# Attention by groups inside the turning of the weights, ScalarE's work placed between whole pairs, and the flag converted behind the keep

**Profile.** One profiled execution on the slowest core, in us unless ns is written; L12 is line 12 of the kernel. 1 busy time (PEld: TensorE's weight loads), 2 busy tenths in 40 slices (PEclk: granted clock), 3 DMA queues, 4 the chain that ended last, 5 costly groups with the idle time before them and its releaser, 6 DMA issues.

```text
span 3164.8 us, 60753 instructions
## 1 busy us (share of the span) xinstructions
PE 2661.7 (84%) x19762; PEld 1946.6 (62%) x19762; DVE 2386.8 (75%) x5879; ACT 1878.4 (59%) x1867; POOL 559.8 (18%) x1159
## 2 busy tenths in 40 slices
PE   4588888888886378989888989888499998999899
PEld 2266666666664145555555555555388887888788
DVE  5688888888875688788888888877777776776555
ACT  4687877778772677777877777873322222333333
POOL 0433333333320112222122222121000000000000
PEclk9799999999987689999999999999799999999999
DMA  4223232232312012222222222234333333544564
GB/s 159 87 92 133 90 122 102 98 126 89 132 71 89 7 48 70 66 75 80 69 80 69 72 69 80 69 80 135 109 118 115 122 118 119 173 162 162 184 213 165
DMA packets 205124, 333.56 MB, mean 105 GB/s; under 512 B 93680, under 2 KB 151792, under 8 KB 205040
## 3 DMA queue, kind: packets, MB, share of 16 engines
q1 hardware_dynamic: 205040, 332.51, 32.0%
HBM read 240.84 MB, written 60.95 MB: 95 GB/s over the span
## 4 chain that ended last, share of the span: by engine, by line
PE 35%; issue 35%; POOLq 8%; ACT 7%; DVE 7%; ACTq 4%; POOL 2%; DVEq 1%; DMA 0%; SPq 0%
PE acc L1623 4%; PE acc L1625 4%; PE acc L1624 4%; ACTq L730 4%; PE acc_z L1623 4%; PE acc_z L1624 4%; PE acc_z L1625 4%; ACT pt L676 3%; PE acc_p L1575 1%; PE acc_p L1577 1%; PE acc_p L1576 1%; POOLq L554 1%; PE acc_p L1628 1%; PE acc_p L1629 1%; PE acc L1628 1%
## 5 line engine op out<-in xcount | busy, mean ns | idle before, releaser
L1623 PE MATMUL acc<-m0h,a_h 128*128 128x257 f16 (+1 forms) x1352 | 376.0, 278 | 34.6 <-issue 28.4
L1575 PE MATMUL acc_p<-m0h,pt 128*128 128x257 f16 x1352 | 380.9, 282 | 0.5 <-ACTq L686 0.5
L1577 PE MATMUL acc_p<-m0h,pt 128*128 128x257 f16 x1352 | 378.0, 280 | 0.0
L1576 PE MATMUL acc_p<-m0l,pt 128*128 128x256 f16 x1352 | 376.5, 278 | 0.0
L1625 PE MATMUL acc<-m0h,a_l 128*128 128x257 f16 (+1 forms) x1352 | 375.7, 278 | 0.0
L1624 PE MATMUL acc<-m0l,a_h 128*128 128x256 f16 x1352 | 373.9, 277 | 0.0
L1623 PE MATMUL acc<-wide,a_h 128*128 128x512 f16 (+1 forms) x1014 | 351.9, 347 | 8.2 <-DVE wide L1413 8.2
L1624 PE MATMUL acc<-wide,a_h 128*128 128x512 f16 (+1 forms) x1014 | 351.3, 346 | 0.0
L1625 PE MATMUL acc<-wide,a_l 128*128 128x512 f16 (+1 forms) x1014 | 350.7, 346 | 0.0
L676 ACT ACTIVATE pt<-acc 128x512 f16<-128x512 f32 (+1 forms) x416 | 225.8, 543 | 166.9 <-PE acc L1552 89.3
L728 ACT ACTIVATE dump<-e,minus_one 128x3327 f16<-128x3327 f32 x104 | 318.9, 3066 | 3.0
(11 more groups left out here) (352 smaller groups left out, 6961.1 us busy)
## 6 DMA issues: line engine op xcount, KB each, us to landing
a<-adj_t SPq DMA_DIRECT2D x104, 832.0 KB, 5.2
pt<-adj_t SPq DMA_DIRECT2D x52, 832.0 KB, 4.4
da_h<-a_h SPq DMA_DIRECT2D x52, 416.0 KB, 2.4
da_l<-a_l SPq DMA_DIRECT2D x52, 416.0 KB, 3.1
a_h<-da_h SPq DMA_DIRECT2D x52, 416.0 KB, 3.2
a_l<-da_l SPq DMA_DIRECT2D x52, 416.0 KB, 3.8
a<-adj_n SPq DMA_DIRECT2D x26, 832.0 KB, 4.4
pt<-adj_n SPq DMA_DIRECT2D x26, 832.0 KB, 4.6
```

The source lines that it names most:

```text
L1575: mm(acc_p[:, 0:D + 1], ph, m0h[:, kt, 0:D + 1], start=kt == 0, stop=False)
L1576: mm(acc_p[:, 0:D], ph, m0l[:, kt, :], start=False, stop=False)
L1577: last = mm(acc_p[:, 0:D + 1], pl, m0h[:, kt, 0:D + 1], start=False, stop=kt == T - 1)
L1623: mm(acc[:, 0:width], wh, mh, start=(pass_no > 1 and kt == 0), stop=False)
```

**Starting point.**

| What | Value |
|---|---|
| median of 3 runs | 3162.1 us |
| profiled execution: its time, its span | 3166.6 us, 3164.8 us |
| TensorE busy (matmul) over the span | 2661.7 us (84%) |
| VectorE busy | 2386.8 us (75%) |
| ScalarE busy | 1878.4 us (59%) |
| GpSimd busy | 559.8 us (18%) |
| 300 to 900 us (first step): TensorE busy, matmuls | 502.19 us, 3798 |
| the same: VectorE, ScalarE busy | 496.56 us, 472.54 us |
| 1400 to 2100 us (second step): TensorE, VectorE, ScalarE busy | 626.52, 573.29, 527.71 us |

**Computes.**

```python
def _adj_from_feats(Xa, W1, W2, W3):
    logits = (Xa @ W1) @ W2 @ (Xa @ W3).T
    idx = jnp.argsort(-logits, axis=1)
    vals = jnp.take_along_axis(logits, idx, axis=1)
    csum = jnp.cumsum(jax.nn.softmax(vals, axis=1), axis=1)
    k_i = jnp.sum(csum < 0.9, axis=1) + 1        # keep the k_i largest of each row
    ...
    return jax.nn.softmax(jnp.where(keep, logits, -jnp.inf), axis=1)

for s in range(2):
    A = _adj_from_feats(Xa, W1, W2, W3)
    Xf = Rf @ Xf                                 # the row-normalized graph
    Xb = Rb @ Xb                                 # the same graph, normalized by columns
    Xa = A @ Xa
    Z = Z + (Xf @ U1[s] + Xb @ U2[s] + Xa @ U3[s])
```

**Modification.** On TensorE, attention is cut into parts that stand between the turns of the same block's weights, each behind the low copies of its own groups instead of behind pt_made; adjacency's parts, sum_flags, the logits and u_products stand in other places. On ScalarE, the exponentials lead the frame in both steps, and a list of orders says which sum or split stands behind which half of which pair. On VectorE, the conversion of the flag to an integer goes from settle to behind keep (ahead of match_replace in the second step), and take_s of the second step goes from the end of a frame to the next one.

```diff
             def take_weights(s, i, between=...):
 ...
-                    if g + 2 >= WG:
-                        act.drain().then_inc(pt_made, 1)
-                    between(g // 2)
+                        if half == 1 and g + 2 >= WG:
+                            act.drain().then_inc(pt_made, 1)
+                        between(g // 2, half)
 ...
+            orders = (((), ('s0',), (), ('h0',), (), ('s1',), (), ('h1', 's2', 's3')),
+                      ((), ('s0',), (), ('s1', 's2'), (), ('s3',), (), ()))
 ...
-                        if s == 0 and new and k in (1, 3):
-                            split_hi(0, f + 1, k // 2)
-                        if s == 0 and new and k in (0, 2):
-                            sum_above(s, nxt, k // 2)
-                        if s == 1 and new:
-                            if k == 0:
-                                exponentials(s, f + 1, nxt)
-                            for n in ((0,), (1, 2), (3,), ())[k]:
-                                last = sum_above(s, nxt, n)
-                                if n == K - 1:
+                        for work in orders[s][2 * n + half]:
+                            if work in ("s0", "s1", "s2", "s3"):
+                                last = sum_above(s, nxt, int(work[1]))
+                                if work == "s3":
                                     last.then_inc(sums_ready, 1)
-                    if new and s == 0:
+                            else:
+                                split_hi(0, f + 1, int(work[1]))
+                    if new:
                         exponentials(s, f + 1, nxt)
 ...
-                    if s == 0 and new:
-                        for k in range(2, K):
-                            last = sum_above(s, nxt, k)
-                        last.then_inc(sums_ready, 1)
 ...
+            def flag_in(s, i):
+                v.drain()
+                v.wait_ge(flags_summed, s * T + i + 1)
+                v.tensor_copy(flag_i[:, :], flag_sum[:, 0:1])
+                v.drain()
+
-            def keep(s, odd):
+            def keep(s, i, odd):
 ...
-                    v.drain()
+                    flag_in(1, i)
                     v.match_replace(win, needles[:, :], win, 0.0)
 
             def settle(s, i, odd):
                 e, win = exps[odd], wins[s][odd]
-                v.drain()
-                v.wait_ge(flags_summed, s * T + i + 1)
-                v.tensor_copy(flag_i[:, :], flag_sum[:, 0:1])
-                v.drain()
                 worst = v.value_load(flag_i[0:1, 0:1], min_val=0, max_val=2 ** 21)
 ...
-                        keep(0, odd)
+                        keep(0, f, odd)
+                        flag_in(0, f)
                         if new:
                             for b in range(2):
                                 split_lo(0, f + 1, b)
                         settle(0, f, odd)
                         take_s(0, f)
                     else:
+                        if taken > 1:
+                            take_s(1, f - 2)
                         if taken > 2:
                             take_z(f - 3)
 ...
-                        keep(1, odd)
+                        keep(1, f, odd)
                         settle(1, f, odd)
-                        if taken > 0:
-                            take_s(1, f - 1)
 ...
             def turned(s, i, odd, between=...):
 ...
                         turn(s, i, odd, h)
-                    between()
+                    between(g // 2, 0)
                     for h in pairs:
                         less_hi(s, i, h)
-                    between()
+                    between(g // 2, 1)
 
-            def attention(s, i):
-                pe.wait_ge(pt_made, s * T + i + 1)
-                wait(pe, attn_taken, s * T + i)
-                for kt in range(T):
+            def attention(s, i, kts):
+                if kts[0] == 0:
+                    wait(pe, attn_taken, s * T + i)
+                pe.wait_ge(wt_lo, weights_group(s, i, kts[-1] // 4) + 1)
+                for kt in kts:
 ...
-                    parts = iter([range(a, b) for a, b in
-                                  zip((0, 4, 7, 10, 13, 17, 20, 23), (4, 7, 10, 13, 17, 20, 23, T))])
-                    def between():
-                        part = next(parts)
-                        if part[0] == 0 and new > 0 and s == 1:
-                            logits(s, f + 1, range(3, NLC))
-                        adjacency(s, summed, kts=part)
-                        if part[0] == (0 if s == 0 else 7) and new > 1:
-                            logits(s, f + 2, range(3))
-                        if part[0] == 13 and s == 1 and ready > 1:
-                            u_products(f - 2)
-                    if new > 0 and (s == 0 or ready == 0):
-                        logits(s, f + 1, range(3, NLC))
+                    # adjacent(a, b): adjacency of those tiles; attend(a, b): attention of those tiles
+                    # first_logits, last_logits: of block f + 2, chunks 0 to 2 and 3 to 6
 ...
-                    sum_flags(s, f)
-                    if ready > 0:
-                        attention(s, done)
+                    def between0(n, half):
+                        if (n, half) == (0, 0):
+                            first_logits()
+                            adjacent(0, 6)
+                        elif (n, half) == (0, 1):
+                            adjacent(6, 17)
+                        elif (n, half) == (1, 0):
+                            adjacent(17, T)
+                        elif (n, half) == (1, 1):
+                            attend(0, 6)
+                        elif (n, half) == (2, 0):
+                            sum_flags(s, f)
+                            attend(6, 10)
+                        elif (n, half) == (2, 1):
+                            attend(10, 16)
+                        elif (n, half) == (3, 0):
+                            attend(16, 24)
+                        else:
+                            last_logits()
+                            attend(24, T)
+
+                    def between1(n, half):
+                        if (n, half) == (0, 0):
+                            first_logits()
+                            adjacent(0, 3)
+                        elif (n, half) == (0, 1):
+                            adjacent(3, 9)
+                        elif (n, half) == (1, 0):
+                            adjacent(9, 14)
+                        elif (n, half) == (1, 1):
+                            adjacent(14, 20)
+                        elif (n, half) == (2, 0):
+                            attend(0, 8)
+                            adjacent(20, 21)
+                        elif (n, half) == (2, 1):
+                            adjacent(21, 22)
+                        elif (n, half) == (3, 0):
+                            adjacent(22, 23)
+                        else:
+                            sum_flags(s, f)
+                            adjacent(23, T)
+                            attend(8, 20)
+                            last_logits()
+                            attend(20, T)
+                            if ready > 1:
+                                pe.wait_ge(kept_ready, s * T + f + 1)
+                                u_products(f - 2)
+
+                    turned(s, done, 1 - odd, between0 if s == 0 else between1)
```

More of the change, by code:

```diff
@@ L669, in take_group, with take_weights @@
                 act.activation(dst, tp[n[1] % 2][:, 0:width], ACT.Copy).then_inc(tp_taken, 1)
-            def take_weights(s, i, between=lambda g: None):
+            def take_weights(s, i, between=lambda n, half: None):
                 def part(g, half, arrived, taken):
@@ L750, in frame, with between @@
                     nxt = 1 - odd
-                    def between(k):
-                        if s == 0 and new and k in (1, 3):
-                            split_hi(0, f + 1, k // 2)
-                        if s == 0 and new and k in (0, 2):
-                            sum_above(s, nxt, k // 2)
-                        if s == 1 and new:
-                            if k == 0:
-                                exponentials(s, f + 1, nxt)
-                            for n in ((0,), (1, 2), (3,), ())[k]:
-                                last = sum_above(s, nxt, n)
-                                if n == K - 1:
+                    def between(n, half):
+                        if not new:
+                            return
+                        for work in orders[s][2 * n + half]:
+                            if work in ("s0", "s1", "s2", "s3"):
+                                last = sum_above(s, nxt, int(work[1]))
+                                if work == "s3":
                                     last.then_inc(sums_ready, 1)
-                    if new and s == 0:
+                            else:
+                                split_hi(0, f + 1, int(work[1]))
+                    if new:
```

(54 more changed lines are left out.)

**Outcome.** New time over old: 1.0368, so slower.

The changed kernel takes 3280.7 us (median of 4 runs, 3278.68 to 3281.79), the kernel before 3162.49 us beside it: 1.0368 times as long, 95% interval 1.0352 to 1.0383. It is 118 us slower, where 68 us were forecast, and above the range of 3175 to 3275 us.

The account below looks back on a forecast made before the run. The first step was taken to be bound by a loop through the early flag sum, 35.3 us against 32.7, 65 us more; the second step, at 43.3 us, adds 8 us. Forecast 3230 us, in 3175 to 3275; slower 0.78.

Parts of the forecast that it names:

- that loop: First step: threshold pass, flag sum on TensorE, ScalarE's copies and last sum, next pass; 35.3 us against 32.7.
- the forecast for the first step: First step's period set by the round through the flag sum: 35.3 us against 32.7, 25 x 2.6 = 65 us more.
- splits that no longer wait for TensorE: First step, ScalarE: its splits stop waiting for TensorE, which takes away about 1.5 us.
- a hidden branch on the flag: First step: the flag's way to VectorE's branch goes behind other work, taking away about 1 us.
- the term for the second step: Second step's period put at 43.3 us, 8 us more in all; called the least certain term.
- u_products (the products with U1, U2 and U3) ahead of the next block's turns: Second step, TensorE: u_products now stands ahead of the next block's turns, a cost given no size of its own.
- five tiles of adjacency behind one sum: Second step: five tiles of adjacency instead of two stand behind a sum of 3.3 us; no separate size.
- the wait of 1.46 us at the third pair: Second step: the change takes away this ScalarE wait of 1.46 us.
- Its two terms: First step 25 x 2.6 = 65 us more; second step 8 us more in all.

**Why the time rose, and where the prediction was right and wrong.**

The kernel became 118 us slower through two waits that the change made on TensorE, 61 us in the first step and 49 us in the second.

The main cause in the first step is where the flag sum stands on TensorE: between the third pair's turns and the correction that ScalarE's low copies wait for. The flag is VectorE's, and VectorE makes it 13.8 us into its own round; so one round of VectorE now leads through TensorE, ScalarE's last sums and GpSimd's level back into the next one. The prediction named that loop and summed it to 35.3 us against 32.7; the mean period measured is 35.11 us, 61 us in all where 65 were forecast. The steps of the sum hold one by one: in one period of 35.29 us it is 13.9 us from the pass to the flag, 1.9 to the copies, 13.5 to the last sum and 6.0 to the next pass, where the prediction had 14.0, 2, 13.4 and 5.9. (Its 13.4 should be 13.2 by its own rows, since the split's wait there is 0.69 us.) Moving the flag sum behind the correction, and nothing else, brought the period to 33.96 us. The move to the early place, made alone in the kernel before, raised it from 32.68 to 36.78 us. That step was right.

What the prediction didn't see is a second ring right behind that loop. ScalarE waits 2.5 us at the second pair, for a correction behind nine tiles of adjacency. That looks like the whole loss (2.5 x 25 = 63 us), and isn't: with the wait almost removed (0.5 us) and the flag left early the period was 35.61 us, since ScalarE then waited 5.85 us at the third pair. Behind the open loop it does count: with the flag moved alone the period stayed 1.3 us above before, and dealing out the parts anew as well took it from 33.96 to 32.31 us. So of the 2.43 us lost in each period the flag's place alone accounts for 1.15, and the rest came back only when both were changed. That the forecast for the first step held without this ring is luck in part: at 33.96 us it is a little shorter than the loop.

Of the gains that the prediction allowed for, splits that no longer wait for TensorE and a hidden branch on the flag, neither shortened the path. ScalarE's splits wait no more, but the copies ahead of them do: 93.0 us from 300 to 900 us, where it was 7.1 before. VectorE's stop at the branch fell from about 1.5 to 0.3 us, and VectorE then waited 3.1 us for ScalarE's second split. These are the waits of the first step (300 to 900 us) in the kernel before

```profile
DVE sc L850 <- issue: 27.9, 19, 1.7
...
DVE a_l L856 <- ACT a_h L636: 8.4, 19, 1.0
```

and in the changed one:

```profile
DVE a_l L854 <- ACT a_h L636: 53.0, 17, 3.1
...
DVE sc L848 <- issue: 4.0, 17, 0.3
```

The step that failed is the term for the second step: the prediction put its period at 43.3 us, 8 us more in all, and it measured 44.92 us and 49 us. Two costs were named there, u_products (the products with U1, U2 and U3) ahead of the next block's turns and five tiles of adjacency behind one sum, and neither was sized from rows. u_products isn't the cause: left where the change put it, with only adjacency dealt out anew, the second step fell to 42.75 us, below the 42.97 us of before; moved up behind the third pair's correction, it made the step 45.64 us. The tiles are the cause. With the exponentials moved to the head of the frame, ScalarE has one sum of 3.3 us between its copies of the first and of the second pair, where it had the exponentials and a sum, 6.5 us. TensorE got six tiles of adjacency, the turns and five more tiles for that time, 11 x 0.65 + 0.9 = 8.1 us, and ScalarE waited 0.7 + 2.8 us; the rest of the gap is that sum and its copies. ScalarE, with GpSimd's guess, is the ring that sets the second step's period, so nothing absorbed it. With four and two tiles there instead, the period fell to 42.75 us and the kernel from 1.0368 to 1.0177 times before, some 60 us.

The waits of ScalarE for TensorE at its copies show the term. From 1500 to 2100 us they were 30.9 us in 14 periods before, 2.2 us in each; in the changed kernel they were, in 13 periods,

```profile
ACT pt L676 <- PE acc L1555: 44.1, 27, 2.8
...
ACT pt L676 <- PE acc L1547: 9.5, 14, 0.7
```

or 4.1 us in each. The 1.9 us between them are about the 1.95 us by which the period grew: the wait of 1.46 us at the third pair went, as forecast, and 3.5 us came at the second. The same subtraction, work of TensorE less work of ScalarE between two pairs, could have been done from the rows of before.

GpSimd's guess adds little: ScalarE's wait for it was 102.9 us in those 14 periods before (7.4 us each) and 101.3 us in the 13 after (7.8 us each). The last section shows what lengthens it; no run isolated it.

The 41 us by which that term fell short are most of the 50 us by which the forecast did. Its two terms make 73 us, not the 68 us by which the stated 3230 us stood above before.

The remaining parts of the change together cost nothing: with the flag sum later and the parts of both steps dealt out anew the kernel took 0.9965 times the time before.

**What to carry to other kernels.**

A wait on an engine holds the work that stands behind it in that engine's order, as TensorE's 1.19 us at the flag held the correction here. Before a sum of flags, a reduction or any other cross-engine handshake is moved up, follow what is queued behind it until it comes back to the engine that makes the flag, and add up that round. When work is dealt out between another engine's steps, compare the two engines' work in each gap, not over the frame; moving one item out of a gap shrinks it for all that stays. A long wait in the trace isn't the loss where another wait right behind it would take its place: to see what it is worth, remove both.

**What the runs showed of the hardware.**

Some of TensorE's longer stops cost more than their own length. In the changed kernel TensorE stood 1.19 us for the flag and the matmuls behind it ran at a granted clock of 1.00 (from 624.6 to 626.5 us). These are the stretches behind the flag in two other kernels that have the flag sum ahead of the correction; the columns are the stretch, its length, the busy time of TensorE, weight loads, VectorE, ScalarE and GpSimd with counts, the granted clock, and DMA. The changed kernel with the first step's adjacency and attention dealt out anew and the flag sum left early, where TensorE stood 3.35 us after a busy stretch at 1.00:

```profile
629.90:633.50 3.60, 3.44 (x18) 2.32 (x19) 3.48 (x2) 0.26 (x1) 0.00 (x0) 0.57 0.00 0
```

The kernel before with the flag sum moved to the early place, where it stood 3.91 us:

```profile
646.90:650.10 3.20, 3.19 (x15) 2.10 (x16) 3.20 (x1) 0.00 (x0) 0.00 (x0) 0.55 0.00 0
```

So after these stops the clock was near its lower level, 1.2 of 2.4 GHz, and twelve matmuls took 2.53 instead of 1.32 us, inside the very loop that set the period. The Trainium skill, page "TensorE: Matmul & The Clock Gate", Part 1, describes two states of the array's clock, 1.2 and 2.4 GHz, and says that an idle array falls back to the lower one; the trace agrees, with starts 0.21 us apart there and 0.11 us apart in the changed kernel.

The period followed the clock. In the first of these two kernels, from 400 to 760 us, periods in which it was 1.41 to 1.42 us from the flag sum to the correction took 35.20 to 35.21 us, and those with 2.62 to 2.63 us took 36.55 to 36.59. Not every stop did it: one of 3.17 us was followed by 1.42 us, another of 3.17 us by 2.06.

The longest stop of the changed kernel's first step is another one. In each period TensorE stands some 7.2 us ahead of the last logits until VectorE has taken an earlier chunk (until 638.81 us in one period), and the granted clock was 0.50 from 635 to 642.5 us; the kernel before had no such stop and 1.00 in all of 610 to 647.5 us. Over 300 to 900 us the clock fell from 0.95 to 0.89. The flag's loop doesn't pass through that stretch; what it costs the second ring, no run isolates.

GpSimd's small instructions were slowed by VectorE. While VectorE's seven keep passes ran (1704.95 to 1709.4 us in the changed kernel), GpSimd's timeline shows

```profile
1706.39 0.72 POOL L542 TENSOR_SCALAR target<-means 128x1 f32<-128x1 f32 x1
1707.26 0.49 POOL L544 TENSOR_TENSOR means<-drop,weigh 128x4 f32<-128x4 f32 x1
...
1709.51 0.20 POOL L549 TENSOR_TENSOR drop<-aimed 128x5 f32<-128x5 f32 x1
```

In a stretch of the kernel before in which those passes hadn't begun the first two took 0.24 and 0.20 us (at 1666.32 and 1666.70). From 1709.51 on, with the passes over, they are short again. The kernel before has it too where the two coincide: at 1710.62 and 1711.48 us, with the keep passes from 1709.84 on, the same two took 0.72 and 0.49 us. The Trainium skill, page "SBUF — State Buffer", section "Who interferes with whom", says that a VectorE instruction with two inputs in SBUF contends with a GpSimd instruction that reads SBUF; the keep passes are of that kind, and the rows agree.
